# Two pairs of cross attention's scores between the router's products, in a decoder layer with a mixture of experts

## The diff under test

In the string ORDER, `wuMRMRdMRMHt2yq2oto` becomes `wuMRqMRqdMRMHt2yoto`. The items are the same; two pairs of scores (`q2`), which stood behind the four router products of the second half of batch 0 and the turn of the maxima, now stand one behind the second and one behind the third turned tile. They are the first two pairs of a stage of cross attention of batch 1, with 77 keys. The order on ScalarE changes with it: their exponentials come between its copies of the router's tiles.

```diff
@@ -271,7 +271,7 @@
     "nwq2f2n2wnqfx2qwxn2fqfqfyhprswtpq2ywoftrsqofwtulpq2o2erwuq2dwuspq2wduqa2d2wuqan3qdqn2wtnqn2ort2qotho2aR2qwM2"
-    "R2q2M2Hewq2f2awlqsnqf2Pan2wn2q2n2Kywqfnf2qwfa2SRvhwuMRMRdMRMHt2yq2otoqtzwuvPKo2qSedwuq2Fq2BXwuawax2Oa2xBkxId"
+    "R2q2M2Hewq2f2awlqsnqf2Pan2wn2q2n2Kywqfnf2qwfa2SRvhwuMRqMRqdMRMHt2yotoqtzwuvPKo2qSedwuq2Fq2BXwuawax2Oa2xBkxId"
     "udpdA3rpt2NADWsrNA2lU2so2lt2n3NBn4onUBhVYyUnonNZn3qnqnenha3U2YyR2wuZMaMq2dYR2qwAuq2M2AHNAwudqUwuUd2PZtNtotot"
```

## The computation

```python
x = _layernorm(x + _attn(x, x, x, sa_wq, ..., sa_bo, True), ln1_g, ln1_b)
x = _layernorm(x + _attn(x, encoder_output, encoder_output, ca_wq, ..., ca_bo, False), ln2_g, ln2_b)
x = _layernorm(x + _moe(x, router_w, router_b, e_w1, e_b1, e_w2, e_b2), ln3_g, ln3_b)

def _attn(...):                      # 16 heads of 16
    scores = jnp.einsum('bqhd,bkhd->bhqk', Q, Kp) / jnp.sqrt(jnp.float32(HD))
    a = jax.nn.softmax(scores, axis=-1)
    ...
def _moe(x, rw, rb, w1, b1, w2, b2):  # E = 8, K = 2
    router_weights = jax.nn.softmax(xf @ rw + rb, axis=-1)
    topw, topi = jax.lax.top_k(router_weights, K)
    topw = jax.nn.softmax(topw, axis=-1)
    ...
```

## The kernel as it stood

| | us |
|---|---|
| median of 3 runs | 758.14 |
| lowest and highest | 756.41, 762.37 |
| the profiled execution | 757.34 |
| its span | 755.6 |
| PE busy | 712.6 (94%) |
| DVE busy | 498.8 (66%) |
| ACT busy | 369.4 (49%) |
| POOL busy | 286.9 (38%) |

### Profiler output for the unedited kernel

The page is one execution under the profiler, slowest core; times in us unless marked ns, Lnnn a source line. Parts: engine busy times, 40 slices in busy tenths (PEclk is TensorE's granted clock), DMA queues, the critical chain, the costliest instruction groups (busy, mean ns, idle before and its releaser), DMA issues.

```text
span 755.6 us, 14560 instructions
## 1 busy us (share of the span) xinstructions
PE 712.6 (94%) x4969; PEld 478.9 (63%) x4969; DVE 498.8 (66%) x1376; ACT 369.4 (49%) x749; POOL 286.9 (38%) x558
## 2 busy tenths in 40 slices
PE   6889999999999999999997899999999999999983
PEld 4444434545464454645563586898999999999941
DVE  5679787678766877656668654465666665666436
ACT  4325465665666676667753446433433333333403
POOL 8305521543653463624653333212332332232114
PEclk9999999999999999999987999999999999999997
DMA  8964421343164021316016873677999999999654
GB/s 273 291 145 129 118 95 46 84 129 128 33 180 127 13 60 49 91 39 183 14 62 216 251 254 98 210 254 239 346 328 342 342 330 338 345 330 336 231 186 164
DMA packets 95154, 140.29 MB, mean 186 GB/s; under 512 B 11855, under 2 KB 81077, under 8 KB 92597
## 3 DMA queue, kind: packets, MB, share of 16 engines
q1 hardware_dynamic: 76357, 107.86, 45.3%
q10 hardware_dynamic: 15072, 22.02, 8.9%
q0 software_dynamic: 3648, 9.45, 3.4%
HBM read 110.65 MB, written 28.65 MB: 184 GB/s over the span
## 4 chain that ended last, share of the span: by engine, by line
PE 76%; DVE 8%; issue 8%; DMA 4%; POOL 2%; ACT 1%; DVEq 0%; SPq 0%; ACTq 0%; POOLq 0%
PE out_acc L984 12%; PE score_pair L961 10%; PE work L932 9%; PE score_pair L855 8%; PE work L849 8%; PE work L906 6%; PE work L855 4%; PE work L1008 4%; DVE neg_part_max L1472 3%; PE score_pair L849 3%; PE work L918 2%; PE work L992 2%; PE work L935 2%; DMA arena<-parts_scratch 1%; PE work L872 1%
## 5 line engine op out<-in xcount | busy, mean ns | idle before, releaser
L1472 DVE TENSOR_REDUCE neg_part_max<-work 128x1 f32<-128x512 f32 (+4 forms) x368 | 213.2, 625 | 66.8 <-PE work L935 36.1
L1244 ACT ACTIVATE arena<-score_pair 128x1024 f32<-128x1024 f32 (+2 forms) x224 | 178.7, 839 | 76.9 <-PE score_pair L961 75.7
L932 PE MATMUL work<-arena 96*128 96x77 bf16 (+4 forms) x640 | 118.2, 277 | 10.7 <-ACT arena L1207 2.7
L984 PE MATMUL out_acc<-arena 128*32 128x512 f32 (+4 forms) x896 | 103.7, 517 | 2.6 <-DVE arena L1492 2.6
L961 PE MATMUL score_pair<-arena 99*128 99x512 bf16 (+2 forms) x448 | 103.9, 337 | 1.0 <-ACT arena L1244 1.0
L1904 POOL DMA_INDIRECT chosen_scratch<-arena,scatter_rows x36 | 35.6, 989 | 174.8 <-DVE arena L1404 174.5
L855 PE MATMUL score_pair<-arena 128*128 128x256 f32 x432 | 97.6, 379 | 0.0
L932 PEld LDWEIGHTS work<-arena 96*128 96x128 bf16 x640 | 49.2, 98 | 74.7 <-issue 30.7
L1960 POOL TENSOR_SCALAR_AFFINE_SELECT arena<-arena 128x256 f32<-128x256 f32 x128 | 51.5, 410 | 118.0 <-ACT arena L1244 116.8
L1177 ACT ACTIVATE arena<-work,expert_b_cols 128x128 f32<-128x128 f32 x180 | 51.1, 369 | 84.2 <-PE work L849 79.4
L849 PE MATMUL work<-arena 128*128 128x128 f32 x720 | 87.2, 278 | 0.1
(11 more groups left out here) (257 smaller groups left out, 958.2 us busy)
## 6 DMA issues: line engine op xcount, KB each, us to landing
arena<-in_L_xattn_e_w SPq DMA_DIRECT2D x54, 1024.0 KB, 6.8
arena<-parts_scratch SPq DMA_DIRECT2D x24, 768.0 KB, 6.0
arena<-in_L_xattn_e_w ACTq DMA_DIRECT2D x18, 1024.0 KB
parts_scratch<-arena_more SPq DMA_DIRECT2D x24, 384.0 KB, 2.6
parts_scratch<-arena_more SPq DMA_DIRECT2D x24, 256.0 KB, 3.0
parts_scratch<-arena_more SPq DMA_DIRECT2D x24, 128.0 KB, 3.0
residual<-in_x SPq DMA_DIRECT2D x4, 512.0 KB, 8.0
tokens_scratch<-residual SPq DMA_DIRECT2D x2, 1024.0 KB, 4.8
```

The costliest lines, as they stand in the source:

```text
L932: m = pe.matmul(bank[:, j * it.w:(j + 1) * it.w], qa[st.half(it.g)][0:R_S, h, n0:n0 + P], k, start=True, stop=not it.last)
L984: m = pe.matmul(o_ps[c * VW:(c + 1) * VW, skip:QG], v, pt[buf][0:rows, j, 0:QG - skip], start=first, stop=last)
L1244: act_e.activation(pt[buf][0:rows, :, 0:w], st2[pair][0:rows, :, 0:w], ACT.Exp, scale=float(HD) ** -0.5).then_inc(pair_taken[pair], 1)
L1472: dve.tensor_reduce(pm[:, it.at, it.t, it.h0:it.h0 + it.nh], bank[:, 0:it.nh * it.w].rearrange("p (j k) -> p j k", j=it.nh), AX.X, ALU.max ...
```

## Timing with the edit

The kernel needs nearly the same time, 0.38% less.

| | before | after |
|---|---|---|
| median of 20 runs, us | 758.53 | 756.22 |
| lowest and highest | 756.41, 765.10 | 753.40, 760.05 |
| the profiled execution | 757.34 | 757.66 |
| its span | 755.6 | 755.9 |

The ratio of after to before is 0.9962, with a 95% interval of 0.9945 to 0.9978. That is 2.9 us less, between 1.7 and 4.2; the two medians alone differ by 2.3. The one profiled execution of after is among the slower ones of its kernel. Its trace shows the gain at the place of the change, and also a place where that execution lost it again.

A forecast was written before the change was run, and what follows sets the result against it. The prediction took TensorE to bound the routing of batch 0's second half; 1.4 us from order plus about 1.3 us from the clock, at under even chances, made likeliest about 2 us: 756.1 us, range 752.0 to 760.0.

The forecast's parts named there:

- The sum's first term: Ahead of the output projection: two score pairs costing 1.85 us come earlier, one nearly free, one adding 0.43; saves 1.4 us.
- The clock: Router products, 386 to 392 us: denser TensorE work may keep the clock up, about 1.3 us more, a little under even chances.
- The second pair: Behind the third turned tile, where there is no wait: it adds 0.43 us.
- the exponential: On ScalarE among the router's tile copies: 1.02 us fits between them, with little to spare.
- TensorE's order held the chain up to the table step: Routing up to 396.2 us: TensorE bounds it, then VectorE's tables; TensorE's saving before that moves the hand-over too.
- The maxima were there in time: Ahead of the first moved pair: maxima sent for at 381.16 us should be there by 383.1 us.
- last to the end: Stages behind the routing: they keep TensorE all but full, so the gain of 1.4 to 2.7 us should last.

## Review

### Why the prediction was right in the result and wrong in some of its terms

- **The main cause.** The change is 2.9 us faster (ratio 0.9962) mainly because TensorE's clock falls less often to half speed in the routed stretch. In the two profiles, before and after, the clock was 0.50 for about 7 us before and 1.00 throughout after, and the stretch from the first turned router tile to VectorE's first table step went from 15.52 to 12.18 us. Eight small extra products in each of the two waits for ScalarE, with the order of the kernel before, gave the same gain (0.9965, 0.9945 to 0.9985). The same sixteen products behind the routing gave none that could be seen (1.000, 0.9977 to 1.0023), with a mean granted clock of 0.9815. Over the timed executions the mean granted clock was 0.9838 with the change and 0.9842 with the filler in the waits, against 0.9797 to 0.9809 in the groups of runs of the kernel before. From 0.9809 to 0.9838 is 0.0029 of 755 us, or about 2.2 us of the 2.9. This is an estimate, as the 0.9809 comes from other executions of the kernel before than those that the 2.9 us were measured against.
- **The sum's first term was mis-sized.** The prediction took 1.4 us as safe: 1.85 us for two score pairs taken out ahead of the output projection, less 0.43 us for the one that fills no wait. But 1.85 us is what two pairs cost at half clock; at full clock they cost 2 x 0.43 us. With the clock up in both kernels the change saves only the filled wait. The trace shows it: 12.69 us for the stretch where the order was changed only behind the routing and the clock happened to stay up, 12.18 us with the change, so 0.51 us. (With the filler behind the routing and the clock up it was 13.51 us, or 12.62 without the 0.89 us of filler.) The other 2.83 us between 15.52 and 12.69 are clock.
- **The clock was given a little under even chances; it was the main part.** The prediction valued it at 1.3 us on top. It is worth 2.8 us between the profile of the kernel before and one that kept the clock, as the score pairs and part of the output projection also run at twice the speed. The size varies: where the clock was down for about 6.8 us the stretch took 15.52 and 15.59 us, where it was down for about 3.4 us it took 14.18 and 14.26. So the prediction expected about 2 us, 1.4 of them sure, and measured were 2.9, of which about 0.5 is order. The first term was 0.9 us too high and the clock's share (about 0.6 us by its chance, against about 2.4) 1.8 us too low, and that they partly cancel, with medians that differ by 2.3 us only, is luck: that is why 756.1 us came so near to 756.22.
- **The second pair is no mere cost, and the exponential did not quite fit.** The prediction called the second pair 0.43 us lost, as it fills no wait, and let an exponential fit between ScalarE's copies. But the first pair's exponential holds up the copy of the third tile by 0.31 us (from the start of the tile's turn to its copy 0.76 us instead of 0.45). With only that pair moved the third router product waited 0.41 us, TensorE was idle for 1.25 us among the router's products against 1.22 us before, and the clock fell between 388.5 and 389 us; the kernel took 758.88 us, ratio 1.000 (0.9973 to 1.0028), with a mean clock of 0.9811. With both moved the second pair fills the new wait, and the idle time was 0.78 us.
- **What was right on the path.** TensorE's order held the chain up to the table step and VectorE's tables came earlier by the full 3.5 us. The maxima were there in time within 0.22 us, though with no margin: in a second profile of the changed kernel the first pair waited 0.2 us for them again, and the stretch was 12.20 us.
- **What the gain meets later.** The prediction let it last to the end. Over many executions 2.9 us do arrive; how much of the gain in the stretch that is can't be said, as the 3.3 us there are one pair of profiles and kernels with the waits open kept the clock in two of five profiles. In one execution the gain need not last: in the profiled one TensorE was 5.0 us ahead at 441 us and 0.6 us late at 455 us, after waiting 2.75 us for row maxima that took 3.31 + 3.97 us to DRAM and back. A second profile of the changed kernel had 0.2 us there, but it was only 0.8 us ahead at that place. With discarded products in the two waits, 3.8 us ahead, it was 0.86 us, and with them behind the routing, 2.1 us ahead, 1.03 us; both lost clock behind it. An order changed only behind the routing, 3.4 us ahead, did not wait. So that wait is no oddity of one execution. With the later pairs moved away from that wait the change gave 0.9946 instead of 0.9962, a difference inside the intervals. What decides these later losses stays open.
- **What stays open of the cause.** With nothing between the router's products the clock fell in three of five profiles, with one score pair there in the one profile taken, and with two score pairs or the filler in none of four. That is few, and the weight lies on the mean clocks of the timed executions. What decides it in an execution with open waits was not found. The Trainium skill, in "TensorE: Matmul & The Clock Gate" (Part 1), says that the clock is set by how busy TensorE has been recently, and that the number of a kernel's products that still run at the low clock varies from run to run. The first agrees with the mean clocks with and without filler (0.9842 and 0.9809). The second is said of the rise at a kernel's start; here the fall varied as well, with 12.69 and 14.26 us for one and the same stretch of one kernel.

### What to carry to other kernels

A short wait of TensorE in a stretch of thin products can cost more than its own length: here two waits of 0.52 us filled with products whose results are thrown away saved 2.7 us (0.9965 of 758.9), as much as useful work moved there. Read the duration of an instruction beside the granted clock before you put it in a sum; work moved out of a low-clock stretch is worth its full-clock time, and the clock is a separate term with a chance. Where the clock is a draw, one profile of each kernel proves little: compare the mean granted clock over many timed executions.

### What was not expected of the hardware

- The same instructions in the same order kept the clock at 1.00 in one execution and fell to 0.56 in another, on one kernel with unfilled waits: 12.69 against 14.26 us for the stretch.
- A transfer of the row maxima, small and always the same, took 1.4 us to DRAM and 2.1 us back at 381 us, where the DMA engines were all but idle (share 0.06), and 3.31 and 3.97 us at 437 us, with 1 MB loads of the experts' weights on their way (share 0.60 and 0.75). The load alone does not explain it: the way to DRAM took 1.93 us in the profile of the kernel before, at a share of 0.59, and 3.07 and 3.15 us in two others, at 0.61 and 0.56. What decides it stays open.
